# A tower of pairwise field products: 31 full blocks of pairs in place of 32 blocks with zero slots

### Which function is being tuned?

```python
e = stack([tbl_f[ids[:, f]] for f in range(32)], axis=1)       # 1024 x 32 x 64, f32
p, q = e[:, ROW], e[:, COL]                                    # the 496 pairs i < j
z = einsum('bne,hne,bnh->bn', p, kernel, q)                    # kernel: 64 x 496 x 64
h = concatenate([z, dense_ctx], axis=1)                        # 1024 x 512
h = maximum(h @ W_top1 + b_top1, 0)                            # 512
h = maximum(h @ W_top2 + b_top2, 0)                            # 256
y = h @ W_top3                                                 # 1024 x 1
```

### What was edited?

The 496 pairs now fill 31 blocks of 16 slots. Of two fields that share a ragged block, m and m', the widths below the group are 2m - first, and the pieces are paired so that they add up to 8. The 16 pairs (2m, 2m + 1) form one more straight block, the diagonal one: for even m it takes the field 2m as the turned operand, with its k transposed on the host, and multiplies by the field 2m + 1; for odd m it is the other way round. There are 16 turned and 15 straight blocks (16 and 16 before), mostly two and two in turn. A ring of 13 turned products and two gather buffers take the place of 11 and three, and the steps tied to block numbers move with the order.

```diff
-def ragged(a):
-    m, i = GROUP_PAIRS * a, SLOTS * a
-    return [(m + 1, i, 3, 0), (m + 2, i, 5, 3)], [(m, i, 1, 0), (m + 3, i, 7, 1)]
+def ragged(*pieces):
+    block, at = [], 0
+    for m in pieces:
+        first = m // GROUP_PAIRS * GROUP
+        block.append((m, first, 2 * m - first, at))
+        at += 2 * m - first
+    assert at == SLOTS
+    return block
+DIAGONAL = [(2 * s + half, s, half) for half in range(HALVES) for s in range(SLOTS)]
...
-    order = ["SS", "TSSTSS", "TSTTSTSTSS", "TSTTSTSTSTSTTT"]
...
+    blocks = [
+        ragged(1, 3), *fulls(4), *fulls(5), ragged(2, 6), *fulls(6), *fulls(7), ragged(5, 7),
+        *fulls(8), *fulls(9), *fulls(10), *fulls(11), ragged(9, 11),
+        *fulls(12), *fulls(13), *fulls(14)[:1], ragged(10, 14), *fulls(14)[1:],
+        *fulls(15)[:1], ragged(13, 15), DIAGONAL, *fulls(15)[1:]]
+    order = "STTSTTS" "STTSSTTSS" "STTSSTTSSTTSSTT"
...
-TRING = 11
-EMBS = 3
-GATHER_AT = [6, 6, 7, 8, 8, 9, 9, 10, 11, 11, 12, 14, 14, 15, 16, 16, 17, 18, 18, 19, 20, 20, 21, 24, 25, 28, 29]
+TRING = 13
+EMBS = 2
+GATHER_AT = [6, 6, 7, 8, 8, 9, 9, 10, 11, 11, 12, 14, 14, 15, 16, 16, 17, 18, 18, 19, 20, 20, 21, 24, 24, 27, 28]
...
-FIRST_TURN_AT = {0: 0, 2: 1, 4: 2, 6: 3, 10: 4, 16: 5, 21: 6}
-EARLY_TURN_AT = 27
+FIRST_TURN_AT = {0: 0, 1: 1, 3: 2, 7: 3, 11: 4, 16: 5, 21: 6}
+EARLY_TURN_AT = 26
...
-LATE_SPREAD_AT, HIDDEN1_AT, LATE_HIDDEN1_AT, HIDDEN2_AT, SUMS_AT, LATE_SUMS_AT, SPREAD_AT = 5, 9, 13, 18, 23, 27, 31
-LAST_SPREAD_AT = 29
+LATE_SPREAD_AT, HIDDEN1_AT, LATE_HIDDEN1_AT, HIDDEN2_AT, SUMS_AT, LATE_SUMS_AT, SPREAD_AT = 5, 9, 13, 18, 23, 26, 30
+LAST_SPREAD_AT = 28
...
+                    if BLOCKS[n] is DIAGONAL:
+                        by_four = emb[t % EMBS][:].rearrange("p (s f e) -> p f s e", f=4, e=EMBED)
+                        done = nc.vector.tensor_tensor(
+                            product.rearrange("p h (s e) -> p h s e", e=EMBED),
+                            u.rearrange("p h (s e) -> p h s e", e=EMBED), by_four[:, 1:3], ALU.mult)
+                        done.then_inc(slot_emptied, 1)
+                        return
...
+                if BLOCKS[n] is DIAGONAL:
+                    for m, s, half in sorted(DIAGONAL):
+                        rows = slice(half * EMBED, (half + 1) * EMBED)
+                        done = nc.tensor.matmul(
+                            u[:, half * BANK + s * EMBED:half * BANK + (s + 1) * EMBED], emb_t[t % 2][rows, m],
+                            k_sb[rows, n * BANK + s * EMBED:n * BANK + (s + 1) * EMBED], start=True, stop=True)
+                    done.then_inc(slot_filled, 1)
+                    return
```

More of the change, by code:

```diff
@@ L35, in full, with fulls @@
     return [(m, SLOTS * c, SLOTS, 0)]
-def ragged(a):
-    m, i = GROUP_PAIRS * a, SLOTS * a
-    return [(m + 1, i, 3, 0), (m + 2, i, 5, 3)], [(m, i, 1, 0), (m + 3, i, 7, 1)]
-def plan_blocks():
-    order = ["SS", "TSSTSS", "TSTTSTSTSS", "TSTTSTSTSTSTTT"]
[L47 to L57, removed]
+def ragged(*pieces):
[7 more added lines that the diff above has]
+DIAGONAL = [(2 * s + half, s, half) for half in range(HALVES) for s in range(SLOTS)]
+def plan_blocks():
+    def fulls(m):
+        return [full(m, c) for c in range(m // GROUP_PAIRS)]
+    blocks = [
[4 more added lines that the diff above has]
+    order = "STTSTTS" "STTSSTTSS" "STTSSTTSSTTSSTT"
+    plan = list(zip(blocks, [kind == "T" for kind in order], strict=True))
+    assert all(len(b) == 1 and b[0][2] == SLOTS for b, turned in plan if turned)
+    return plan
 PLAN = plan_blocks()
@@ L74, in part_of @@
 def part_of(parts, n):
-    return next(p for p, (_, stop) in enumerate(parts) if max(m for m, _, _, _ in BLOCKS[n]) < stop)
+    return next(p for p, (_, stop) in enumerate(parts) if max(piece[0] for piece in BLOCKS[n]) < stop)
 LOW = SLOTS // 2
@@ L84 @@
 SRING = 5
-TRING = 11
-EMBS = 3
-GATHER_AT = [6, 6, 7, 8, 8, 9, 9, 10, 11, 11, 12, 14, 14, 15, 16, 16, 17, 18, 18, 19, 20, 20, 21, 24, 25, 28, 29]
+TRING = 13
+EMBS = 2
+GATHER_AT = [6, 6, 7, 8, 8, 9, 9, 10, 11, 11, 12, 14, 14, 15, 16, 16, 17, 18, 18, 19, 20, 20, 21, 24, 24, 27, 28]
 OWN_GATHER_AT = [0, 1, 1, 2, 3]
 FIRST_GATHERS = {16: ("turn", 0, 1), 18: ("u", 0, 2), 20: ("turn", 0, 2), 23: ("u", 0, 4), 24: ("u", 0, 5),
-                 27: ("turn", 0, 3), 29: ("u", 0, 6), 31: ("u", 0, 7)}
+                 27: ("u", 0, 6), 29: ("turn", 0, 3), 31: ("u", 0, 7)}
 assert len(GATHER_AT) + len(OWN_GATHER_AT) == FIELDS
@@ L111, in places @@
 def places(n):
[L113 to L117, removed]
+    if BLOCKS[n] is DIAGONAL:
+        return [(half * SLOTS + s, 2 * m, 2 * m + 1) for m, s, half in DIAGONAL]
+    return [(half * SLOTS + at + d, i0 + d, 2 * m + half)
+            for half in range(HALVES) for m, i0, w, at in BLOCKS[n] for d in range(w)]
 def act_slots(n):
@@ L251, in build @@
         gathered = [[sem(f"gathered{b}_{p}") for p in range(len(PARTS))] for b in range(EMBS)]
-        k_loaded = [sem(f"k_loaded{c}") for c in range(NB // K_PER_LOAD)]
+        k_loaded = [sem(f"k_loaded{c}") for c in range(K_WITH_PART[-1])]
         issued = sem("issued")
@@ L317, in _ @@
                         sp.wait_ge(first_gathered[p], 16 * 2 * (last - first))
-                    cols = slice(c * K_PER_LOAD * BANK, (c + 1) * K_PER_LOAD * BANK)
+                    cols = slice(c * K_PER_LOAD * BANK, min((c + 1) * K_PER_LOAD, NB) * BANK)
                     sp.dma_start(k_sb[:, cols], k_pairs[:, cols]).then_inc(k_loaded[c], 16)
@@ L661, in k_by_block @@
 def k_by_block(k):
-    order = np.full((HALVES, NB, SLOTS), PAIRS)
+    blocks = np.empty((HALVES, EMBED, NB, SLOTS, EMBED), k.dtype)
     for n in range(NB):
         for s, i, j in places(n):
-            order[s // SLOTS, n, s % SLOTS] = pair_row(i, j)
-    padded = np.concatenate([k, np.zeros((EMBED, 1, EMBED), k.dtype)], axis=1)
-    return np.concatenate([padded[:, order[half].reshape(-1)].reshape(EMBED, -1) for half in range(HALVES)])
+            pair = k[:, pair_row(i, j)]
+            swapped = BLOCKS[n] is DIAGONAL and s < SLOTS
+            blocks[s // SLOTS, :, n, s % SLOTS] = pair.T if swapped else pair
+    return blocks.reshape(HALVES * EMBED, NB * BANK)
 def kernel(**inputs):
```

### What did one profiled run look like?

How to read it: one execution, slowest core, us unless ns; L and a number is a source line. 1 busy time by engine, 2 the same in 40 slices (tenths; PEclk the granted TensorE clock), 3 DMA queues, 4 the chain that set the end, 5 groups by cost and what they waited for, 6 DMA issues and landing times.

```text
span 407.0 us, 13543 instructions
## 1 busy us (share of the span) xinstructions
PE 377.6 (93%) x4528; PEld 275.4 (68%) x4528; DVE 360.0 (88%) x479; ACT 316.7 (78%) x2887; POOL 241.9 (59%) x260
## 2 busy tenths in 40 slices
PE   0477888999999999999999999999999999999997
PEld 0255566687766877687775877677776877678766
DVE  0259998999999999999999999999999999999981
ACT  1158875799859997699859997699959998599972
POOL 5777777777765776467745777457745777510000
PEclk9999999999999999999999999999999999999999
DMA  3577771111111111011101111011110111000000
GB/s 87 180 218 222 234 221 31 28 27 28 28 23 24 28 28 28 18 22 28 30 18 22 27 31 27 19 21 28 28 21 19 29 31 29 16 10 2 2 3 0
DMA packets 14565, 19.53 MB, mean 48 GB/s; under 512 B 7192, under 2 KB 7840, under 8 KB 14496
## 3 DMA queue, kind: packets, MB, share of 16 engines
q0 software_dynamic: 8192, 8.40, 10.4%
q1 hardware_dynamic: 6304, 10.27, 8.0%
HBM read 18.65 MB, written 0.00 MB: 46 GB/s over the span
## 4 chain that ended last, share of the span: by engine, by line
PE 84%; DVE 6%; DMA 3%; POOL 3%; issue 3%; ACT 0%
PE u_ps L510 28%; PE u_ps L517 26%; PE side_ps L532 14%; PE side_ps L566 7%; DVE prod_t L421 4%; PE side_ps L575 3%; POOL emb L299 3%; DMA emb<-tbl,ids_sb 3%; PE u_ps L491 3%; DVE prod_s L434 2%; PE u_ps L593 1%; PE side_ps L585 1%; PE side_ps L558 1%; PE u_ps L607 0%; DMA ids_sb<-ids 0%
## 5 line engine op out<-in xcount | busy, mean ns | idle before, releaser
L342 ACT ACTIVATE prod_s<-prod_s 128x64 f32<-128x64 f32 x1408 | 297.2, 403 | 79.8 <-DVE prod_s L434 79.0
L299 POOL DMA_INDIRECT emb<-tbl,ids_sb x256 | 241.7, 944 | 115.4 <-issue 55.8
L342 ACT ACTIVATION_READ_ACCUMULATOR prod_s<-prod_s 128x1 f32 x1408 | 279.7, 318 | 0.0
L434 DVE TENSOR_TENSOR prod_s<-u_ps,emb 128x640 f32<-128x640 f32 (+4 forms) x192 | 157.2, 859 | 14.9 <-PE u_ps L517 14.9
L510 PEld LDWEIGHTS u_ps<-emb_t,k_sb 64*128 64x128 f32 x2048 | 130.4, 190 | 44.5 <-issue 23.2
L421 DVE TENSOR_TENSOR prod_t<-u_ps,emb_t 128x1024 f32<-128x1024 f32 x128 | 154.7, 1214 | 6.3 <-PE u_ps L510 6.3
L510 PE MATMUL u_ps<-emb_t,k_sb 64*128 64x128 f32 x2048 | 137.9, 278 | 5.3 <-DVE prod_t L421 2.3
L517 PE MATMUL u_ps<-k_sb,emb_t 64*128 64x512 f32 (+4 forms) x768 | 139.6, 480 | 2.6 <-DVE emb_t L408 1.4
L517 PEld LDWEIGHTS u_ps<-k_sb,emb_t 64*128 64x128 f32 x768 | 60.5, 192 | 25.4 <-issue 13.0
L532 PE MATMUL side_ps<-prod_t,pick_sb 128*32 128x256 f32 x1024 | 63.3, 382 | 0.0
L444 DVE TENSOR_REDUCE h<-prod_s 128x4 f32<-128x256 f32 x128 | 52.1, 407 | 0.0
(11 more groups left out here) (23 smaller groups left out, 33.4 us busy)
## 6 DMA issues: line engine op xcount, KB each, us to landing
k_sb<-k_pairs SPq DMA_DIRECT2D x16, 512.0 KB, 4.0
emb<-tbl,ids_sb POOLq DMA_INDIRECT x256, 2.5
w_sb<-w SPq DMA_DIRECT2D x1, 1024.0 KB
w_sb<-w SPq DMA_DIRECT2D x1, 512.0 KB
h<-dense SPq DMA_DIRECT2D x8, 8.0 KB
out<-y_row SPq DMA_DIRECT2D x8, 0.5 KB
ids_sb<-ids SPq DMA_DIRECT2D x1, 112.0 KB, 2.3
id_sb<-ident SPq DMA_DIRECT2D x1, 64.0 KB, 2.2
```

Source lines behind the costliest of these rows:

```text
L299: nc.gpsimd.indirect_dma_start(emb[t % EMBS][:, f * EMBED:(f + 1) * EMBED], None, tables[f], bass.IndirectOffsetOnAxis(ap=ids_sb[:, t, f:f ...
L342: done = nc.scalar.activation(slot, slot, ACT.Copy, accum_out=acc_ps[:, t % 2, column:column + 1])
L434: done = nc.vector.tensor_tensor(product[:, :, cols], u[:, :, cols], low.unsqueeze(1).to_broadcast([P, HALVES, w * EMBED]), ALU.mult)
```

### What were the times without the change?

| what | us |
|---|---|
| measured, median of 3 | 409.14 |
| profiled execution | 408.82 |
| its span | 407.0 |
| TensorE matmul busy | 377.6 (93%) |
| VectorE busy | 360.0 (88%) |
| ScalarE busy | 316.7 (78%) |
| GpSimd busy | 241.9 (59%) |
| TensorE waiting for gathers, the longest such wait | 19.0, 14.2 |

### Did it help?

The edit cost 2.5% of the run time.

The changed kernel takes 419.04 us (median of 8 runs, 418.34 to 419.95), the kernel before 408.91: a ratio of 1.0248, with an interval of 1.0233 to 1.0262. It is slower by 10.1 us, where 402.3 us was forecast.

What follows compares the result with a forecast made beforehand. The prediction took TensorE to bound the kernel between 30 and 360 us, with little slack on VectorE. Seven tiles, first tile and end gave 409.1 - 6.6 - 0.5 + 0.3 = 402.3 us, range 399.8 to 405.3.

Steps and rivals of the forecast that it cites:

- I take 0.8: Diagonal block on TensorE, per tile: its sixteen matmuls of 64 columns take 0.8 us, giving back another 0.05 or so.
- ScalarE still has room: ScalarE in each tile: it sums 180 columns in place of 176, some 2% more, and still has room.
- the ring of product buffers: ScalarE's ring of five: straight blocks two by two were said to fit in it.
- 0.3 us for ScalarE: End of the kernel: two straight blocks close together before the last transposes of the sums; ScalarE may hold TensorE, 0.3 us back.
- In the first tile the gathers set the pace; there I count half a block: First tile: gathers set the pace, so only half a block is gained, 0.5 us.
- VectorE did not take over: VectorE, per tile: it loses 1.9 us, more than TensorE loses, so it does not take over.
- 0.95 was forecast: Seven tiles: each gets 0.95 us shorter with a straight block taken off TensorE, 6.6 us in all.
- The rival named for the slower side: Diagonal block: weights don't hide, 2.2 us instead of 0.86; eight tiles end near 412 us; chance of slower 0.04.

### Why was the prediction wrong?

**The main cause.** Per tile the change does take one block off TensorE, but it puts two losses in its place. ScalarE's copy of the logits of the tile before, queued behind the sums of a straight block, holds TensorE for 1.2 us per tile, and the diagonal block takes 1.73 us where a straight block takes 0.86. With that copy issued ahead of the sums the kernel took 410.85 us in place of 419.04. With the diagonal block as two wide matmuls, which leaves out the choice of the field for each slot and so only prices the block, it took 412.80; with both 405.04, faster than the 408.81 of the kernel before. The two losses add up (8.2 and 6.2 us alone, 14.0 together) and make more than the slowdown of 10.1 us. The copy is the larger one: with the wide diagonal block alone a tile still took 46.67 us, where it took 46.54 before the change; with the copy moved alone it took 46.11. A third loss, in the first tile, is told below.

**"I take 0.8" for the diagonal block: a count was misread, and the wrong row was scaled.** The prediction put the block's sixteen matmuls of 64 columns between sixteen transposes (0.64 us) and what it took for sixteen matmuls of 128 columns (0.89 us), both from rows with "x16". These counts are records of the profile. The page of the kernel before has, for the turned blocks and for the transposes:

```profile
L510 PE MATMUL u_ps<-emb_t,k_sb 64*128 64x128 f32 x2048 | 137.9, 278 | 5.3 <-DVE prod_t L421 2.3
...
L491 PE MATMUL u_ps<-id_sb,emb 64*128 64x64 f32 x256 | 14.5, 239 | 19.2 <-DMA emb<-tbl,ids_sb 19.0
```

The program issues 8 tiles x 16 blocks x 8 = 1024 matmuls in the turned blocks, so that a matmul of 32-bit floats is two records here, and 8 x 32 = 256 transposes, so that a transpose is one. The 0.64 us did belong to sixteen transposes, 40 ns each, but the 0.89 us belonged to eight matmuls, 111 ns each. The diagonal block's sixteen matmuls (32 records) took 1.73 us, 108 ns each, although each has only half the columns. Sixteen times 111 ns, 1.78 us, would have been near it; the transposes, with operands of the same shape, were no measure for a matmul. With two wide matmuls the block took 0.86 us and the kernel 6.2 us less. The Trainium skill, "TensorE: Matmul & The Clock Gate", section "LDWEIGHTS (loading the stationary operand)", says that loading weights takes a time set by their columns alone; by its formula 107 ns for 128, an estimate. The trace agrees only in part: the 108 and 111 ns are near it, but the transposes, each with a load of 128 weight columns of its own, follow one another every 40 ns. What sets the 108 ns was not tried by itself.

**"ScalarE still has room": true of its share, not of its order.** ScalarE went from 316.7 to 320.6 us busy, somewhat less than the forecast of some 2% more. But it works through its program in order, and what counted was one small copy in that order. From block 10 to block 23 the new order has eight straight blocks, where the old one had six. ScalarE needs 2.5 us for the sums of one; it was busy for 21 us with hardly a gap up to that copy, and TensorE waited for it 7 times, 8.4 us in all. The prediction judged by the ring of product buffers and did not ask which of TensorE's steps wait for ScalarE, nor that block 23, where the copy stands, turned from a turned block into a straight one. That the whole engine is overloaded by straight blocks two by two is ruled out: with the copy moved ahead, and the same sums in the same order, the wait went and TensorE waited for ScalarE nowhere else. The change also brought the step of TensorE that waits, its second portion of sums, one block nearer: three blocks (2.8 us) stand between the two portions, where four (3.7 us) stood. With four the wait of 1.2 us would be some 0.3 us, an estimate; no run set this back by itself. At the end of the kernel the prediction put 0.3 us for ScalarE; 1.2 us were lost there, and hardly anything with the copy moved. The sums and the logits share a bank of PSUM. The Trainium skill, "PSUM — Partial Sum Buffer", section "PSUM bank collisions raise a hardware error", says that two engines at one bank and quadrant at once collide even at other columns, and by that the wait can't simply be left out. No run here shows it, since all keep the wait.

**"In the first tile the gathers set the pace; there I count half a block": 4.2 us lost in place of 0.5 won.** The last four turns of the first tile stood two or three blocks ahead of their first use before, and right ahead of it, or one block, now. TensorE waits for VectorE's copies of the turned fields (5.7 us, 1.9 before), and the granted clock, whole in the kernel before, falls to its lower level in two stretches. With these turns moved one or two blocks ahead the kernel took 417.13 us, 1.9 less; the kernel before with its turns moved back took 413.43, 4.2 more. Letting the gathers start earlier gave nothing (419.11 us), as it only moved the wait from the fields to the copies. That gathers set the pace was right as such: up to 41.8 us the chain of waits of the changed kernel goes mostly through GpSimd's issues of gathers. What the prediction put at nothing was the place of the turns. The surplus of the diagonal block of this tile is 0.9 us more; some 1.4 us of the 4.2 stay unexplained, and the split is rough. The two kernels with the wide diagonal block have the same program up to the first hidden layer of tile 1, and in their profiles it starts at 85.34 us, with one stretch of low clock, and at 86.89 us, with two. Neither the cost of the low clock nor the two gather buffers were tried by themselves.

**What was right.** VectorE did not take over: its ragged and diagonal multiplies took 1366 and 1224 ns where 1359 and 1214 were reckoned, and it is idle more than before, although it lost 1.3 us per tile and not 1.9. A removed straight block is worth at least what was said: without the two losses a tile takes 45.39 us, 1.15 less than the 46.54 of before, where 0.95 was forecast. The rival named for the slower side, a diagonal block whose weights don't hide, had the right part and about the right size (2.2 us, 1.73 measured), but it is not what made the tiles longer: with the copy moved and the diagonal block as it is, a tile took 46.11 us, 0.43 less than before. That this kernel took 410.85 us, near the rival's 412, is luck: what it lost, it lost in the first tile.

### What carries over to other kernels?

Before a row's time is scaled, compare its count with the instructions that the program issues: here a matmul was two records and a transpose one, and that factor of two ate the gain of a whole block. Scale matmuls from matmuls, not from transposes. When the order of work changes, look in every in-order engine at the small steps that another engine waits for, and what now stands ahead of them: an engine at 77% busy can hold one at 90%. Numbers tied to places in the order (where a turn, a copy or a sum is issued) carry a distance to their use; keep the distance, not the number.

### What was not expected of the hardware?

A matmul with weights of its own costs about the same for 64 columns (108 ns) as for 128 (111 ns), in pairs on the two halves of the array, while a transpose with 64 columns, on the same halves and with weights of its own, costs 40 ns. And a few us in which TensorE is mostly idle can cost more than the idle time: after it had been busy for 1.40 of 4 us the granted clock was 0.57 of full speed over the next 4 us, and a straight block took 1.82 us where it takes 1.13 at the higher level. After another such stretch, with 1.46 of 4 us busy, the clock stayed whole.
